# A four-layer graph network: the repeated passes written out with constants in place of register loops

**Profiler page.** How to read it: one execution, slowest core, us unless ns; L and a number is a source line. 1 busy time by engine, 2 the same in 40 slices (tenths; PEclk the granted TensorE clock), 3 DMA queues, 4 the chain that set the end, 5 groups by cost and what they waited for, 6 DMA issues and landing times.

```text
span 416.9 us, 9004 instructions
## 1 busy us (share of the span) xinstructions
PE 390.3 (94%) x2906; PEld 356.2 (85%) x2906; DVE 338.6 (81%) x1193; ACT 211.3 (51%) x497; POOL 202.1 (48%) x274
## 2 busy tenths in 40 slices
PE   7788999999999999999999999999999999999877
PEld 6668888898979899898989897989989898887756
DVE  2985778979797988979797979888797978778883
ACT  3726254655656555546455565555464655423221
POOL 4623242565463647383655636373737464433132
PEclk9879999999999999999999999999999999999998
DMA  6232200000000000000000000000000000000001
GB/s 170 76 95 84 88 16 1 2 0 26 0 25 0 25 0 0 25 0 25 0 25 0 25 0 25 0 15 10 0 25 0 25 2 25 2 25 2 1 27 51
DMA packets 19551, 9.83 MB, mean 24 GB/s; under 512 B 1744, under 2 KB 19408, under 8 KB 19536
## 3 DMA queue, kind: packets, MB, share of 16 engines
q1 hardware_dynamic: 18832, 9.18, 7.6%
q10 hardware_dynamic: 704, 0.46, 0.5%
HBM read 5.44 MB, written 4.19 MB: 23 GB/s over the span
## 4 chain that ended last, share of the span: by engine, by line
PE 68%; DVE 16%; issue 6%; ACT 5%; SPq 1%; DMA 1%; DVEq 1%; POOL 1%
PE wide L970 33%; PE bank2b L970 10%; PE bank0b L970 10%; DVE xn L609 9%; PE bank0a L970 5%; PE bank2a L970 4%; PE wide L978 2%; ACT z_hi L398 2%; PE bank0b L978 2%; PE bank0a L978 2%; DMA x_all<-in_x_dram 1%; DVE stats L593 1%; POOL rstd L269 1%; DVE x_all L744 1%; ACT p L465 1%
## 5 line engine op out<-in xcount | busy, mean ns | idle before, releaser
L265 POOL TENSOR_TENSOR var_eps<-meanvar,eps_t 128x4 f32<-128x4 f32 x64 | 14.0, 219 | 136.3 <-DVE meanvar L600 136.3
L609 DVE TENSOR_SCALAR xn<-x_all,meanvar,rstd 128x128 f32 (+1 forms) x192 | 69.9, 428 | 1.4 <-POOL rstd L269 1.3
L269 POOL TENSOR_TENSOR rstd<-var_eps,minus_half 128x4 f32<-128x4 f32 x64 | 65.4, 1022 | 3.8
L307 POOL TENSOR_TENSOR pT<-exp_s,adjT 128x512 f32<-128x512 f32 x32 | 40.8, 1276 | 49.8 <-ACT exp_s L443 49.8
L593 DVE BATCH_NORM_STATS2 stats<-x_all 128x6 f32 (+1 forms) x256 | 55.3, 278 | 6.0 <-DMA x_all<-in_x_dram 4.2
L970 PE MATMUL wide<-z_hi,adjT_hi 128*128 128x256 f32 x192 | 58.1, 302 | 0.7 <-DVE z_lo L809 0.6
L970 PE MATMUL wide<-z_hi,adjT_lo 128*128 128x256 f32 x192 | 54.3, 283 | 0.0
L970 PE MATMUL wide<-z_lo,adjT_hi 128*128 128x256 f32 x192 | 54.2, 282 | 0.0
L398 ACT ACTIVATE z_hi<-wide 128x512 fp32r<-128x512 f32 (+1 forms) x51 | 29.2, 572 | 31.6 <-PE wide L970 31.6
L970 PE MATMUL wide<-w_hop_hi,hT_hi 128*128 128x256 f32 x128 | 42.6, 333 | 2.6 <-DVE hT_lo L823 1.6
L809 DVE TENSOR_TENSOR z_lo<-wide,z_hi 128x512 fp32r<-128x512 f32 (+1 forms) x51 | 32.9, 647 | 10.1 <-ACT z_hi L398 10.1
(11 more groups left out here) (195 smaller groups left out, 1112.8 us busy)
## 6 DMA issues: line engine op xcount, KB each, us to landing
x_all<-in_x_dram SPq DMA_DIRECT2D x32, 128.0 KB, 2.2
out_dram<-x_all SPq DMA_DIRECT2D x32, 128.0 KB, 1.8
w_raw<-in_L_gnn_weight_dram SPq DMA_DIRECT2D x1, 448.0 KB, 5.8
adj_nat<-in_adj_dram ACTq DMA_DIRECT2D x1, 256.0 KB, 6.3
w<-in_L_gnn_W_dram SPq DMA_DIRECT2D x2, 64.0 KB, 4.6
q_nat<-in_L_gnn_q_dram ACTq DMA_DIRECT2D x1, 64.0 KB, 2.3
k_nat<-in_L_gnn_k_dram ACTq DMA_DIRECT2D x1, 64.0 KB, 2.5
v_sb<-in_L_gnn_v_dram ACTq DMA_DIRECT2D x1, 64.0 KB, 6.3
```

Of the source, the lines that this page charges most:

```text
L265: nc.gpsimd.tensor_tensor(var_eps[n][:], meanvar[n][:, :, 1], eps_t[:], ALU.add).then_inc(var_eps_ok[n], 1)
L269: nc.gpsimd.tensor_tensor(rstd[n][:], var_eps[n][:], minus_half[:], ALU.pow).then_inc(rstd_ok[n], 1)
L307: nc.gpsimd.tensor_tensor(pT[:, b], exp_s[:, b], adjT[:], ALU.mult).then_inc(pT_ok[b], 1)
L609: last = nc.vector.tensor_scalar(xn[n][:, t, :], x_all[:, g, t, :], meanvar[n][:, t, 0:1], rstd[n][:, t:t + 1], ALU.subtract, ALU.mult)
```

**Timings so far.**

- time, median of 3 runs: 420.47 us (419.8 to 420.87)
- profiled execution, span: 416.9 us, 9004 instructions
- TensorE matmul busy: 390.3 us (94%)
- TensorE weight loads busy: 356.2 us (85%)
- VectorE busy: 338.6 us (81%)
- ScalarE busy: 211.3 us (51%)
- GpSimd busy: 202.1 us (48%)
- chain that ended last: PE 68%, DVE 16%, issue 6%, ACT 5%
- granted TensorE clock, 91 to 385 us: 1.00

**Computes.**

```python
# x: (32, 256, 128) float32; adj: (256, 256) float32, 0 or 1, symmetric, with the diagonal
h = relu(layernorm(x)); x = x + L0(h, adj, q, k, v)      # exp(8*tanh(QK^T/(8*sqrt(128)))) * adj, normalised by row, @ h @ v
h = relu(layernorm(x)); x = x + L1(h, adj, adj, w_1)     # h and adj^1..3 @ h (both adjacencies are adj), 7 weights
h = relu(layernorm(x)); x = x + L2(h, adj, others, self_, att)  # leaky-relu pair scores, softmax over axis 1, att @ h
h = relu(layernorm(x)); x = x + L3(h, adj, W, e, bias)   # learnt softmax over the edges; its diagonal @ h0, the rest @ h1
```

**Patch.** Every loop over a register becomes a Python loop, so that its passes stand in the program one after the other, with the addresses and the semaphore counts as constants. The bodies are the same.

```diff
@@ sync
-            with sp.Fori(1, NG) as g:
+            for g in range(1, NG):
                 sp.wait_ge(s_x, g * 32)
                 for jt in range(T):
                     sp.dma_start(x_all[:, g, jt * GB:(jt + 1) * GB, :], x_v[g, jt]).then_inc(s_x, 16)
-            with sp.Fori(0, NG - 1) as g:
+            for g in range(0, NG - 1):
                 sp.wait_ge(x_ok[3], g + 1)
@@ gpsimd
-            with pool.Fori(LAYERS - 1, NG - 1) as s:
+            for s in range(LAYERS - 1, NG - 1):
                 body(s)
@@ scalar
-            with act.Fori(LAYERS - 1, NG - 1) as s:
+            for s in range(LAYERS - 1, NG - 1):
                 body(s)
@@ vector
-            with dve.Fori(LAYERS - 1, NG - 1) as s:
+            for s in range(LAYERS - 1, NG - 1):
                 body(s)
@@ tensor
-            with pe.Fori(LAYERS - 1, NG - 1) as s:
+            for s in range(LAYERS - 1, NG - 1):
                 body(s)
```

**Forecast.** The prediction took TensorE to set the pace at about 22.8 us a pass, and summed 12 passes x about 0 us, at worst 1.1 us slower, with head and tail essentially untouched, to 420.5 us, range 416.5 to 425.

**Outcome.** The kernel now needs 1.4% more time.

| | before | after |
|---|---|---|
| time, median | 420.51 us (4 runs) | 424.81 us (424.42 to 426.88, 4 runs) |
| ratio after to before, 95% interval | | 1.0145 [1.011, 1.0181] |
| profiled execution, span | 416.9 us | 422.7 us |
| instructions | 9004 | 8243 |
| VectorE busy | 338.6 us | 348.3 us |

The kernel got slower, by 1.0 to 1.5%. Three lines of the page after answer to those read before: the two instruction queues, and the group of the normalisations.

What follows compares the result with a forecast made beforehand.

Steps and rivals of the forecast that it cites:

- TensorE sets the pace: In the repeated stretch TensorE bounds a pass of about 22.8 us, with one visible wait per pass, 0.56 us for VectorE's normalised tile.
- the turn of the loop: Between passes: it doesn't make TensorE's 0.56 us wait, since VectorE runs straight from one pass into the next normalisations.
- TensorE's wait at the layer 3 transposes: Each pass, 0.56 us: VectorE's four normalisations take 2.10 us, overlapping GpSimd's 1.27 us product; 0.65 us in the constant pass.
- that term: TensorE's wait for the normalised tile over twelve passes: at worst 12 x (0.65 - 0.56) = 1.1 us slower.
- The step that failed: Twelve looped passes: the register and branch work removed runs ahead on the sequencers, so the path changes by 12 x about 0 us.
- The test behind that step: Pass s = 15 behind the loop, already with constants: normalisations again 2.10 us, GpSimd again 0.24 us after, TensorE waits 0.65 us.
- Fetch: Instruction queues: eleven more copies of a pass add some 0.29 MB over 270 us, about 1 GB/s, small.
- The strongest way to slower: Fetch late once or twice a pass on TensorE or VectorE, about 1 us a pass, 432 us; slower by over 0.3%: 0.30.
- The way to faster: Shifted issue moves normalisations out of GpSimd's product, 12 x 0.56 = 6.7 us less, 413.8 us; faster by over 0.3%: 0.24.

**Why the prediction was right or wrong.**

The main cause: with constant addresses VectorE does the attention output some 0.24 us sooner in each pass, and that moves GpSimd's 1.3 us subtraction for layer 2 in front of the last of VectorE's four layer 1 normalisations. That one is held until GpSimd is done. The four then take 2.08 us in place of 1.11 us, TensorE, which transposes their results, starts those transposes 0.65 us later (0.49 us of it beyond the modelled end of its last matmul), and eleven of the twelve passes that were a loop go from 22.75 to 23.51 us. With VectorE's loop alone put back the changed kernel ran at 0.998 of the kernel before; with VectorE's loop alone written out the kernel before ran at 1.0165 of itself; with one useless 0.2 us operation a pass added on VectorE the changed kernel ran at 1.000, and with one wait added on GpSimd at 0.998.

- The prediction held that TensorE sets the pace and that the turn of the loop isn't on the path. That was right. With every engine but VectorE written out a pass took 22.80 us, and with VectorE alone written out the one pass without a collision took 22.75 us; neither is shorter than the loop's 22.75 us.
- It held that TensorE's wait at the layer 3 transposes comes from VectorE's normalisations meeting GpSimd's product of the attention weights, and not from the loop. The second half was right: the wait stayed without the loop, 7.8 us in all in place of 6.8 us, and the prediction allowed 1.1 us for that term. For the first half no run moved that product away, but the trace before has the same mark there: the second of the four started 0.01 us behind GpSimd, took 1.34 us and ended 0.09 us behind it (325.26 to 326.60, GpSimd 325.25 to 326.51), and the other three took 0.34 us each.
- The step that failed is "the change removes register and branch work that runs ahead on the sequencers, and what is left on the path is the same: 12 passes x about 0 us". The register work doesn't run ahead everywhere. Between a reciprocal of 128 x 2 numbers and the update that needs it VectorE has nothing else to do, and it showed: the update came 0.31 us after the reciprocal's start with a register and 0.19 us with a constant, twice a pass. By itself that saving is worth nothing, since VectorE then waits 1.23 us in place of 1.01 us for ScalarE; what it does is move GpSimd. The step put that second meeting of the two engines at nothing; it measured 0.70 us a pass (VectorE's loop alone written out) and 8.4 us over the twelve passes with all loops written out.
- The test behind that step was sound and was read for half a pass. The kernel before holds one pass with constants behind its loop, and the prediction compared only the layer 3 normalisations there. In the second half of that same pass the trace of the kernel before already showed the loss, in these rows of its timeline:

```profile
361.41 2.07 DVE L609 TENSOR_SCALAR xn<-x_all,meanvar,rstd 128x128 f32<-128x128 f32 x4
...
362.12 1.28 POOL L347 TENSOR_TENSOR hh_low_lo<-hh_low,hh_low_hi 128x512 fp32r<-128x512 f32 x1 [0.74 <-ACT hh_low_hi L398]
...
363.54 0.66 PE L978 MATMUL bank0b<-ident,xn 128*128 128x128 f32 x4 [0.92 <-DVE xn L609]
```

In the passes by register the same transposes showed no wait at all. From the layer 3 to the layer 1 transposes the constant pass took 13.53 us (350.01 to 363.54), a pass by register 12.92 us (190.70 to 203.62), and the changed kernel 13.54 us (192.77 to 206.31). Twelve times that 0.61 us is 7.3 us, which would have forecast some 428 us from the trace before alone; 424.81 us was measured.

- Fetch was sized about right, and its harmlessness too: 0.33 MB more was fetched, where 0.29 MB had been estimated. With VectorE's loop alone put back the program still took 0.46 MB and the kernel wasn't slower; with VectorE's alone written out it took 0.24 MB and had the full loss. The Trainium skill, in "Runtime: NRT & Kernel Launch", section "Instruction fetch mechanics", says that a long straight program is streamed in blocks of 16 KiB and that crossing one is mostly hidden, and that a taken branch whose target is not in the window stalls. The trace agrees with the first part (23 packets in 0.38 MB on one queue, and nearly no loss over the twelve passes). A stall at the loop's branches, whose removal would have made the change faster, doesn't show; nor did the instruction queues of the kernel before move anything between 100 and 340 us, so no branch there had to fetch its target.
- The strongest way to slower was named as late fetch, at 432 us. The direction was that of the outcome, the mechanism not. That the stated range reached up to 425 and so just covers 424.81 us is luck: no term of the sum led there. The way to faster, that shifted issue would free the normalisations from GpSimd, was the right mechanism with the wrong sign: the shift was there, and it pushed a second group of them into GpSimd's way.

**What to carry to other kernels.**

In a pipeline where two engines can block each other, removing work from an engine that doesn't set the pace isn't neutral: ask whose input becomes ready earlier, and what that operation will then meet. Where such a meeting is decided by 0.1 to 0.2 us, fix the order with a wait rather than leave it to chance; here one wait on GpSimd gave back the whole loss. And where a kernel already holds a pass in the changed form, compare the whole of it with its neighbours, from the same step to the same step, before reading any single wait.

**What the runs showed of the hardware.**

- VectorE's `tensor_scalar` from on-chip memory (128 x 128 float32) doesn't slow down beside a GpSimd `tensor_tensor` (128 x 512) of 1.29 us, it is held until that ends. With VectorE's loop alone written out the held one took 1.31 us, with a median of 0.34 us, and ended 0.08 us after GpSimd's. In the changed kernel, and in it with two small writes added, GpSimd started 0.68 to 0.80 us behind the first of the four, and the held one's end followed GpSimd's by 0.08 to 0.09 us in every pass with a collision. The Trainium skill, in "SBUF — State Buffer", section "Who interferes with whom", says that the two engines share a pair of ports, that `tensor_scalar` in its two-port mode takes it, and that whichever starts first has it for the whole instruction; the trace agrees, down to the order deciding who waits.
- In the other order GpSimd is held, but for little, since a normalisation is short. Its operation took 1.39 us when it started 0.24 us ahead of the recorded end of the fourth normalisation, 1.33 us when 0.18 us ahead, and 1.28 us when 0.11 us ahead. The first two end 1.15 us behind the fourth normalisation, as if their work had begun only 0.13 us ahead of its recorded end (1.28 - 1.15).
- A register as part of an address cost 0.12 us in front of an operation that depends on the one just before it (0.31 against 0.19 us), and nothing that shows where the engine was busy. A register as the count of a semaphore wait cost nothing that shows (0.22 and 0.20 us between dependent operations in both kernels).
- In four of the five kernels with VectorE written out, VectorE stood for 0.46 us once or twice in the twelve passes before a small operation, though the operation that the profile names as releaser had long ended. It showed in neither kernel with VectorE's loop. Each of these seven waits ended 0.7 to 1.0 us before a packet on the smaller instruction queue: with VectorE alone written out they ended at 177.07 and 354.92 us, and packets started at 177.7 and 355.6 us. That points to the engine crossing from one fetched block of its program to the next; at the other packets of that queue no unexplained wait of this length showed, and no run tested the reading. In the changed kernel the first of them made its pass 0.71 us shorter than the passes beside it (22.80 us), as it delayed GpSimd's subtraction to 1.06 us behind the first normalisation and so past the collision.
